# Causal masks of a diagonal block as 64 by 64 products, with the far quarter masked inside the score product

## The chip, the cores and the metric

One Trainium2 chip, one of its cores. The metric is device time in microseconds (us) of one execution of the whole program; lower is better. PE is the matrix engine (TensorE), DVE the vector engine, ACT the scalar engine, POOL GpSimd, SP the engine that issues most transfers.

## The reference

A transformer block on 32 sequences of 512 tokens and 256 channels: modulated layer norm, causal attention with 16 heads of 16 channels and a linear position bias, an output product, then a feed-forward part with ternary weights. Only the attention's scores are touched here:

```python
logits = jnp.einsum('bihd,bjhd->bhij', q, k) * scale
rel = pos[None, :] - pos[:, None]
logits = logits + SLOPES[None, :, None, None] * rel[None, None, :, :]
causal = pos[:, None] >= pos[None, :]
logits = jnp.where(causal[None, None, :, :], logits, -jnp.inf)
attn = jax.nn.softmax(logits, axis=-1)
out = jnp.einsum('bhij,bjhd->bihd', attn, v).reshape(Bc, Tc, Dc)
```

## The kernel before

The program has two phases, attention and feed-forward, the second after the first has ended. The attention goes batch by batch (32 sequences), each batch in four groups of four heads. Every engine runs its own instruction stream, written out by hand; semaphores join them, and a hardware loop runs over two batches a pass.

**Scores are computed twice.** For a softmax, first the row maxima are needed: `max_scores` (line 649) makes products with query tokens on the partitions, into the bank `mx_bank`; DVE reduces each to `row_max`, which is transposed (line 747), negated, and sent by a transfer into row 63 of the stacked queries. Then `exact_scores` (line 671) makes the products once more with key tokens on the partitions, minus the maximum, into `ex_bank`; ACT takes the exponential into `probs`, and `values` (line 708) multiplies by the values, in `pv_bank`. The two kinds are interleaved: while the maximum product of one group runs, the exact product of an earlier group stands beside it. A product sums over 63 or 64 rows: a head's stacked queries and keys (`q_st`, `k_st`) hold high and low parts of 16 channels in three of every four rows, and additive rows in the fourth (rows 3, 7, 11, ...), of which five carry the position bias; the others are zero except row 63. One head of a pair lies on partitions 0 to 63, the other on 64 to 127, so a maximum product and an exact product can use two different row halves of the array.

**Units and steps.** A group has ten units, `u` from 0 to 9, each filling one bank of 512 columns. By blocks of 128 tokens that are needed at all, a unit holds one product of 512 columns (u = 0, 1, 4, 5), two products of 256 and 384 columns in two steps (u = 2, 3, 6, 7), or two of 256 in one step (u = 8, 9). A step is written in this order: the maximum product, the exact product, the masks of the first, the masks of the second. After a step other products of PE may follow: value products after u = 1, 3, 5 and 7, transpositions, projections and the output product after others, depending on the group.

**Masks.** In each product one block of 128 by 128 (two for u = 8, 9) lies on the diagonal, where later tokens must be masked. `add_masks` (line 688) accumulates a large negative number onto it by two matmuls of the constant `masks`: for each half of 64 columns one product with 64 rows and all 128 output rows. Each stationary side is a set of unit rows that also has one row for "all later than this half", so the two matmuls cover the triangles and the quarter in which every key is later than every query. The stationary side of all score and mask products is 64 rows by 128 columns; `values` uses 128 rows by 32 columns (a head has 32 output rows), the transposition of `row_max` 128 by 16, all others 128 by 128.

Of the kernel before, what the change touches and what calls it, by code (L numbers as in the profile page):

```python
# [12 lines left out]
P = 128  # L13
T = 512
# [10 lines left out]
KH = HID // P  # L25
EPS = 1e-5
MASKED = -1e30
MASK_WIDTH = 2 * P + 64
MASK_COLS = 2 * MASK_WIDTH
MODS = 6 * C  # L30
M_ROW = 63


MISC_USES = (4, 6, 6, 4)
# [29 lines left out]
def attention_phase(nc, io, keep, ctx):  # L64
# [15 lines left out]
    def sb(name, shape, dt=F32):  # L80
        return ctx.enter_context(nc.sbuf_tensor(name, shape, dt))
# [15 lines left out]
    gate = [sb(f"gate{i}", [P, C]) for i in range(2)]  # L97
    masks = sb("masks", [P, MASK_COLS], BF16)
    half_pow = sb("half_pow", [P, NT])
# [69 lines left out]

    mask_in = attn[0][:, 1:NT, :].rearrange("p t c -> p (t c)")[:, 0:MASK_COLS]  # L170
    c_t, e_t, d_t, silu = (attn[0][:, 0, 64 * i:64 * i + KC * NB].rearrange("p (k b) -> p k b", k=KC) for i in range(4))
    w_mod = probs[0][:, 0:6, :].rearrange("p u n -> p (u n)").rearrange("p (k n) -> p k n", k=KC)
    rows = probs[1][0:NB, 0:3, :].rearrange("p u n -> p (u n)")
# [35 lines left out]
    with nc.Block() as block:  # L209
# [65 lines left out]
        def _(pool):  # L275
# [5 lines left out]
            def body(b, hb, par):  # L281
# [24 lines left out]
                for s in range(4):  # L306
                    m, mg = MAXT[s]
                    if there(b + m):
# [3 lines left out]
                        for half in range(2):  # L312
                            pool.dma_start(q_st[(par + m) % 2][M_ROW:P:64, 2 * mg + half, :].bitcast(F32),  # L313
                                           neg_max[mg % 2][8 * half:8 * half + 8, :].bitcast(F32)).then_inc(max_in[mg % 2], 16)
# [280 lines left out]
        def _(pe):  # L595
# [3 lines left out]
            for j in range(4):  # L599
                for k in range(KC):  # L600
                    ins = pe.matmul(col_ps[:, j, :], w_mod[:, k, j * P:j * P + P], silu[:, k, :],
                                    start=(k == 0), stop=(k == KC - 1))
            ins.then_inc(mod_ok, 1)
            for i in range(3):
                for k in range(KC):
                    ins = pe.matmul(row_ps[i], silu[:, k, :], w_mod[:, k, 512 * i:512 * i + 512],
                                    start=(k == 0), stop=(k == KC - 1))
# [27 lines left out]
            def max_scores(n, g, u, q, step):  # L635

                side, v, bank = u % 2, u // 2, mx_bank[u % 2]
                rows = slice(64 * side, 64 * side + M_ROW)
                if step == 0:
# [12 lines left out]
            def max_masks(u, step):  # L652
                side, v, bank = u % 2, u // 2, mx_bank[u % 2]
                at = (P, 3 * P) if v == 4 else (3 * P if v % 2 == 0 or step else 0,)
                ins = add_masks(bank, 0, side, at)
                if step == steps(u) - 1:
                    ins.then_inc(mx_ps, 1)
# [16 lines left out]
            def exact_masks(u, step):  # L674
                side, v, bank = (u + 1) % 2, u // 2, ex_bank[u % 2]
                at = (0, 2 * P) if v == 4 else (3 * P if v % 2 and step == 0 else 0,)
                ins = add_masks(bank, 1, side, at)
                if step == steps(u) - 1:
                    ins.then_inc(ex_ps, 1)

            def add_masks(bank, which, side, at):

                rows, first = slice(64 * side, 64 * side + 64), MASK_WIDTH * which
                steps_ = masks[rows, first + 2 * P:first + 2 * P + 64]
                for half in range(2):
                    rows_of = masks[rows, first + P * half:first + P * half + P]
                    for i, block in enumerate(at):
                        ins = pe.matmul(bank[:, block + 64 * half:block + 64 * half + 64], rows_of, steps_, start=False,  # L688
                                        stop=(half == 1 and i == len(at) - 1))
                return ins  # L690

            def values(n, g, q, keys):
# [591 lines left out]
def round_12(a):  # L1284

    m, e = np.frexp(a)
    return np.ldexp(np.rint(np.ldexp(m, 12)), e - 12)


def alibi_rows():  # L1290

    start = 2.0 ** (-8.0 / HEADS)
    slopes = np.asarray([start * start ** i for i in range(HEADS)], np.float32).astype(np.float64)
    pos = np.arange(T, dtype=np.float64)
    q = np.zeros((P, PAIRS, T))
    k = np.zeros((P, PAIRS, T))
    for head, slope in enumerate(slopes):
        base, pair = 64 * (head % 2), head // 2
        hi = round_12(slope)
        left = -slope * pos  # L1300
        terms = [(hi + 0 * pos, pos), (slope - hi + 0 * pos, pos)]
        for _ in range(3):
            piece = round_12(left)
            terms.append((piece, 1 + 0 * pos))
            left = left - piece
        for row, (a, b) in enumerate(terms):
            q[base + 4 * row + 3, pair], k[base + 4 * row + 3, pair] = a, b
        k[base + M_ROW, pair] = 1.0

    return tuple(np.ascontiguousarray(a[3::4].reshape(P // 4, NT, 2 * T).transpose(1, 0, 2)).reshape(P, 2 * T).astype(np.float32)  # L1310
                 for a in (q, k))


def mask_factors():

    r = np.arange(64)
    one = np.eye(64)
    late = np.where(r[None, :] > r[:, None], MASKED, 0.0)
    late[63] = MASKED
    upper, last = one.copy(), np.zeros((64, 64))  # L1320
    upper[63], last[63] = 0.0, 1.0
    parts = [upper, 0 * one, last, upper, late]
    early = np.where(r[:, None] > r[None, :], MASKED, 0.0)
    early[0] = MASKED
    lower, first = one.copy(), np.zeros((64, 64))
    lower[0], first[0] = 0.0, 1.0
    parts += [lower, first, 0 * one, lower, early]
    return np.tile(np.concatenate(parts, 1), (2, 1)).astype(np.float32)


def constants():
    q, k = alibi_rows()
    return {"q_rows": q, "k_rows": k, "mask": mask_factors(), "ident": np.eye(P, dtype=np.float32)}
# [29 lines left out]
```

## Time and profile before

| | before |
|---|---|
| median of the runs | 2757.52 us (2 runs, 2756.49 to 2758.55) |
| profiled execution | 2758.62 us |
| its span, first to last instruction | 2756.6 us |
| PE busy | 2573.9 us (93%) |
| DVE, ACT, POOL busy | 2043.5, 1454.9, 1140.1 us |
| mean granted TensorE clock | 0.964 |

The page has the busy time of each engine and the span in 40 equal slices; a digit is the busy share of a slice in tenths. The views below it group instructions by line and shape, list them in order of time, sum what an engine waited for, or cut the span into stretches. A matmul's end is modelled, so in the timeline the distance between two starts tells more than a duration. PEld is the loading of a matmul's stationary side, with its own records. The attention lasts until some 1870 us; the feed-forward fills the rest.

### The profile page before, as it was taken

To read this page: it belongs to the slowest core of one execution; us is meant where nothing else is said; L and a number is where in the kernel's file an instruction comes from. 1 tells how busy PE (TensorE), PEld (TensorE's weight loads), DVE (VectorE), ACT (ScalarE), POOL (GpSimd) and SP (SyncE) were. 2 spreads that over 40 slices of the span, in tenths; PEclk is the share of its full clock that TensorE was granted. 3 is DMA by queue.
4 is the path that set the end of the run, shared out by engine and by line. 5 is a ranking of instruction groups with operands and counts; after the bars stand their busy time and mean duration, and the time that the engine had idled before them with its cause. 6 is when DMAs were issued, how large, how long until landed. Compare 5 with 4: busy or idle time off the path is not lost. (4 is left out here: it accounts for less than half of the span.)

```text
span 2756.6 us, 70761 instructions
## 1 busy us (share of the span) xinstructions
PE 2573.9 (93%) x24622; PEld 1752.6 (64%) x24622; DVE 2043.5 (74%) x4279; ACT 1454.9 (53%) x2574; POOL 1140.1 (41%) x1301
## 2 busy tenths in 40 slices
PE   4999999999999999999999999996999999999998
PEld 2666666656565566665665666654777777777777
DVE  5677767677676676776766767656899899998996
ACT  1455555555555555555545555552555555555555
POOL 2112211122112221222112211215888888888885
PEclk7899999999999999999999999996999999999999
DMA  6233323332333333332333323313121222212221
GB/s 213 74 89 94 98 78 93 89 102 75 86 94 90 94 80 89 92 103 74 90 87 98 88 79 93 92 36 113 58 86 59 84 66 77 86 59 84 66 77 50
DMA packets 202843, 236.80 MB, mean 86 GB/s; under 512 B 38162, under 2 KB 146194, under 8 KB 202292
## 3 DMA queue, kind: packets, MB, share of 16 engines
q1 hardware_dynamic: 193348, 228.23, 29.7%
q0 software_dynamic: 9200, 4.47, 0.7%
q8 instruction: 206, 3.38, 0.5%
q14 instruction: 89, 0.73, 0.1%
HBM read 92.85 MB, written 35.85 MB: 47 GB/s over the span
## 5 line engine op out<-in xcount | busy, mean ns | idle before, releaser
L369 ACT ACTIVATE probs<-ex_bank 128x512 f32<-128x512 f32 x1280 | 743.0, 601 | 820.4 <-PE ex_bank L688 812.4
L649 PE MATMUL mx_bank<-k_st,q_st 63*128 63x256 f32 (+2 forms) x2048 | 729.4, 412 | 74.0 <-issue 44.5
L671 PE MATMUL ex_bank<-q_st,k_st 64*128 64x256 f32 (+2 forms) x2048 | 719.8, 409 | 0.8 <-ACT probs L369 0.6
L649 PEld LDWEIGHTS mx_bank<-k_st,q_st 63*128 63x128 f32 x2048 | 367.7, 190 | 274.5 <-issue 199.9
L313 POOL DMA_DIRECT2D q_st<-neg_max x256 | 141.0, 554 | 964.6 <-PE ex_bank L688 839.0
L534 DVE TENSOR_REDUCE row_max<-mx_bank 128x1 f32<-128x512 f32 x512 | 341.9, 684 | 204.9 <-PE mx_bank L688 204.5
L688 PE MATMUL mx_bank<-masks 64*128 64x64 bf16 x4096 | 432.8, 197 | 0.0
L688 PE MATMUL ex_bank<-masks 64*128 64x64 bf16 x4096 | 428.9, 196 | 0.0
L708 PE MATMUL pv_bank<-probs,v_ones 128*32 128x512 f32 (+3 forms) x4096 | 391.8, 455 | 0.1
L671 PEld LDWEIGHTS ex_bank<-q_st,k_st 64*128 64x128 f32 x2048 | 365.9, 188 | 7.8 <-ACT probs L369 3.0
L536 DVE TENSOR_REDUCE row_max<-mx_bank 128x1 f32<-128x128 f32 x512 | 147.4, 288 | 241.4 <-PE mx_bank L688 236.4
L688 PEld LDWEIGHTS mx_bank<-masks 64*128 64x128 bf16 x4096 | 219.6, 97 | 117.3 <-issue 40.5
L537 DVE TENSOR_REDUCE row_max<-mx_bank 128x1 f32<-128x384 f32 x512 | 279.6, 546 | 0.0
L1167 DVE SCALAR_TENSOR_TENSOR f_uc<-f_u,f_mm,gain 128x1024 f32<-128x1024 f32 x128 | 251.6, 1965 | 4.5
L1259 PE MATMUL down_ps<-tern,f_ulo 128*128 128x256 f32 x1024 | 251.4, 283 | 0.9 <-DVE f_y L1155 0.9
L1260 PE MATMUL down_ps<-tern,f_uhi 128*128 128x256 f32 x1024 | 251.5, 284 | 0.0
L1065 ACT ACTIVATE f_uhi<-ut_ps 128x1024 fp32r<-128x1024 f32 x128 | 131.3, 1026 | 219.3 <-PE ut_ps L1231 219.3
L688 PEld LDWEIGHTS ex_bank<-masks 64*128 64x128 bf16 x4096 | 218.0, 96 | 39.7 <-issue 19.6
L1245 PE MATMUL up_ps<-tern,f_hlo 128*128 128x512 f32 x512 | 232.7, 454 | 0.0
L1246 PE MATMUL up_ps<-tern,f_hhi 128*128 128x512 f32 x512 | 205.0, 400 | 0.0
L1259 PEld LDWEIGHTS down_ps<-tern,f_ulo 128*128 128x128 f32 x1024 | 193.6, 189 | 7.0 <-DVE f_ulo L1174 1.1
L539 DVE TENSOR_REDUCE row_max<-mx_bank 128x2 f32<-128x512 f32 x256 | 168.1, 683 | 38.5 <-PE mx_bank L688 35.5
(153 smaller groups left out, 5305.4 us busy)
## 6 DMA issues: line engine op xcount, KB each, us to landing
q_st<-dense_q_hi SPq DMA_DIRECT2D x512, 64.0 KB, 2.1
k_st<-dense_k_hi SPq DMA_DIRECT2D x512, 64.0 KB, 2.1
x<-in_x SPq DMA_DIRECT2D x32, 512.0 KB, 4.8
q_st<-dense_q_lo SPq DMA_DIRECT2D x256, 64.0 KB, 2.1
k_st<-dense_k_lo SPq DMA_DIRECT2D x256, 64.0 KB, 2.1
res<-in_x SPq DMA_DIRECT2D x32, 512.0 KB, 4.4
x_rows<-res SPq DMA_DIRECT2D x32, 512.0 KB, 3.3
f_x<-x_rows SPq DMA_DIRECT2D x32, 512.0 KB, 4.7
```

The lines of the kernel that those rows point to most:

```text
L369: act.activation(probs[g % 2][:, u, :], ex_bank[u % 2][:, :], ACT.Exp).then_inc(exp_ok, 1)
L534: ins = dve.reduce_max(out[:, v // 2, side, 3:4], bank[:, :], AX.X)
L537: ins = dve.reduce_max(out[:, v // 2, side, 2:3], bank[:, P:512], AX.X)
L649: pe.matmul(bank[:, at:at + keys], q_st[q][rows, pair, P * block_:P * block_ + P], k_st[q][rows, pair, 0:keys], start=(half == 0), stop=False)
L671: pe.matmul(bank[:, at:at + T - first], k_st[q][rows, pair, P * keys:P * keys + P], q_st[q][rows, pair, first:T], start=(half == 0), stop= ...
L688: ins = pe.matmul(bank[:, block + 64 * half:block + 64 * half + 64], rows_of, steps_, start=False, stop=(half == 1 and i == len(at) - 1))
L708: ins = pe.matmul(pv_bank[g % 2][32 * hh:32 * hh + 32, P * keys:T], v_ones[q][:, keys, HG * g + hh, :], moving, start=(keys == 0), stop=(k ...
L1167: dve.scalar_tensor_tensor(out=u_c[mt % 2][:, :], in0=u_act[mt % 2][:, :], scalar=minus_mean[mt % 2][:, 0:1], in1=gain2[:, :], op0=ALU.add ...
L1245: pe.matmul(out, h_lo[par][:, k, tok], w, start=False, stop=False)
L1246: ins = pe.matmul(out, h_hi[par][:, k, tok], w, start=False, stop=(k == KC - 1))
L1259: pe.matmul(out, u_lo[bt % 2][:, P * i:P * i + P], w, start=(i == 0), stop=False)
L1260: ins = pe.matmul(out, u_hi[bt % 2][:, P * i:P * i + P], w, start=False, stop=(i == KH - 1))
```

## The change

Four additive rows that were zero now carry, for each of the four blocks, a term that is one for queries ahead of the block's second half on one side and -2^80 for keys from there on, so the score product itself masks the quarter of a diagonal block in which every key is later. `add_masks` is left with the two triangles of 64 by 64: for each half, a product of 64 rows with a stationary side of 64 columns (the identity), into 64 output rows. The constant `masks` shrinks from 640 columns to 192. The number of mask products stays.

```diff
-MASK_WIDTH = 2 * P + 64
-MASK_COLS = 2 * MASK_WIDTH
+MASK_COLS = 3 * 64
+FUTURE = -2.0 ** 80
...
-                rows, first = slice(64 * side, 64 * side + 64), MASK_WIDTH * which
-                steps_ = masks[rows, first + 2 * P:first + 2 * P + 64]
+                rows = slice(64 * side, 64 * side + 64)
                 for half in range(2):
-                    rows_of = masks[rows, first + P * half:first + P * half + P]
-                    for i, block in enumerate(at):
-                        ins = pe.matmul(bank[:, block + 64 * half:block + 64 * half + 64], rows_of, steps_, start=False,
-                                        stop=(half == 1 and i == len(at) - 1))
+                    for block in at:
+                        ins = pe.matmul(bank[64 * half:64 * half + 64, block + 64 * half:block + 64 * half + 64], masks[rows, 0:64],
+                                        masks[rows, 64 * (1 + which):64 * (2 + which)], start=False, stop=(block == at[-1]))
...
+        for first in range(64, T, P):
+            terms.append((1.0 * (pos < first), FUTURE * (pos >= first)))
...
     r = np.arange(64)
-    one = np.eye(64)
     late = np.where(r[None, :] > r[:, None], MASKED, 0.0)
...
+    return np.tile(np.concatenate([np.eye(64), late, late.T], 1), (2, 1)).astype(np.float32)
```

The order of PE's instructions at the two steps of unit u = 2, where a score product follows the masks at once; the numbers at a row's end are output rows by columns, "x2" two alike. First of before:

```order
L649 MATMUL mx_bank<-k_st,q_st 128x256
L671 MATMUL ex_bank<-q_st,k_st 128x256
L688 MATMUL mx_bank<-masks 128x64 x2
L688 MATMUL ex_bank<-masks 128x64 x2
L649 MATMUL mx_bank<-k_st,q_st 128x384
```

and of the change:

```order
L649 MATMUL mx_bank<-k_st,q_st 128x256
L671 MATMUL ex_bank<-q_st,k_st 128x256
L686 MATMUL mx_bank<-masks 64x64 x2
L686 MATMUL ex_bank<-masks 64x64 x2
L649 MATMUL mx_bank<-k_st,q_st 128x384
```

Nothing moved; the masks have 64 output rows each in place of 128. The second place is the end of unit u = 3, where a projection of 128 rows by 128 columns (`misc`) follows the masks. Before:

```order
L649 MATMUL mx_bank<-k_st,q_st 128x384
L671 MATMUL ex_bank<-q_st,k_st 128x384
L688 MATMUL mx_bank<-masks 128x64 x2
L688 MATMUL ex_bank<-masks 128x64 x2
L778 MATMUL misc<-h_hi,w_qkv_lo 128x512
```

and of the change:

```order
L649 MATMUL mx_bank<-k_st,q_st 128x384
L671 MATMUL ex_bank<-q_st,k_st 128x384
L686 MATMUL mx_bank<-masks 64x64 x2
L686 MATMUL ex_bank<-masks 64x64 x2
L776 MATMUL misc<-h_hi,w_qkv_lo 128x512
```

Here too the sequence stays, and no other engine's order differs but for the width of the mask constant's transfer and copy in the setup.

## Rows read from the trace of the kernel before

**Rows 1.** The page: span, PE's busy time, PE's granted clock by slice.
```profile
span 2756.6 us, 70761 instructions
...
PE 2573.9 (93%) x24622; PEld 1752.6 (64%) x24622; DVE 2043.5 (74%) x4279; ACT 1454.9 (53%) x2574; POOL 1140.1 (41%) x1301
...
PEclk7899999999999999999999999996999999999999
```

**Rows 2.** Stretches: length; busy PE, PEld, DVE, ACT, POOL; clock; DMA share; GB/s.
```profile
110.00:1830.00 1720.00, 1662.30 (x19327) 1057.26 (x19328) 1203.41 (x2770) 918.78 (x1733) 387.18 (x554) 0.98 0.34 89
```

**Rows 3.** Timeline of PE: start us, us, engine, line, out<-in, shapes.
```profile
803.69 0.38 PE L649 MATMUL mx_bank<-k_st,q_st 63*128 63x256 f32 x1
...
803.92 0.20 PE L688 MATMUL mx_bank<-masks 64*128 64x64 bf16 x1
...
803.96 0.19 PE L688 MATMUL mx_bank<-masks 64*128 64x64 bf16 x1
...
803.99 0.42 PE L649 MATMUL mx_bank<-k_st,q_st 63*128 63x384 f32 x1
...
804.25 0.20 PE L688 MATMUL mx_bank<-masks 64*128 64x64 bf16 x1
...
804.29 0.19 PE L688 MATMUL mx_bank<-masks 64*128 64x64 bf16 x1
804.41 0.66 PE L756 MATMUL misc<-ident,o_sum 128*128 128x128 f32 x4
...
811.78 0.36 PE L649 MATMUL mx_bank<-k_st,q_st 63*128 63x256 f32 x1
...
811.99 0.20 PE L688 MATMUL mx_bank<-masks 64*128 64x64 bf16 x1
```

**Rows 4.** Timeline of PE, cut where the value products' passes part.
```profile
802.50 0.64 PE L708 MATMUL pv_bank<-probs,v_ones 128*32 128x512 f32 x4
...
802.95 0.61 PE L708 MATMUL pv_bank<-probs,v_ones 128*32 128x512 f32 x4
803.38 0.38 PE L747 MATMUL misc<-ident,row_max 128*16 128x128 f32 x2
...
805.72 0.53 PE L708 MATMUL pv_bank<-probs,v_ones 128*32 128x384 f32 x4
...
806.07 0.51 PE L708 MATMUL pv_bank<-probs,v_ones 128*32 128x384 f32 x4
806.50 0.50 PE L778 MATMUL misc<-h_hi,w_qkv_lo 128*128 128x512 f32 x1
```

**Rows 5.** Groups by line and shape: count, busy us, mean ns, idle before.
```profile
L708 PE MATMUL pv_bank<-probs,v_ones 128*32 128x384 f32 x1024 | 109.1, 498 | 0.0
...
L649 PEld LDWEIGHTS mx_bank<-k_st,q_st 63*128 63x128 f32 x2048 | 367.7, 190 | 274.5 <-issue 199.9 <-DVE row_max L534 32.3 <-DVE row_max L537 15.4
...
L688 PEld LDWEIGHTS mx_bank<-masks 64*128 64x128 bf16 x4096 | 219.6, 97 | 117.3 <-issue 40.5
...
L747 PEld LDWEIGHTS misc<-ident,row_max 128*16 128x16 f32 x256 | 23.5, 101 | 98.6 <-issue 61.6 <-DVE row_max L534 33.2 <-DVE res L585 3.6
```

**Rows 6.** Waits from 300 to 1600 us: who for whom, us, times, longest.
```profile
PE mx_bank L649 <- issue: 41.0, 11, 4.0
...
PEld mx_bank L649 <- DVE row_max L534: 13.0, 47, 0.4
PEld mx_bank L649 <- DVE row_max L537: 9.6, 49, 0.2
...
PEld mx_bank L649 <- DVE row_max L539: 4.1, 12, 0.3
```

**Rows 7.** A stretch (columns as in rows 2), and PE's timeline in it.
```profile
385.00:388.50 3.50, 3.50 (x24) 1.40 (x16) 1.17 (x4) 0.57 (x2) 0.01 (x1) 0.50 0.74 201
...
387.06 0.58 PE L649 MATMUL mx_bank<-k_st,q_st 63*128 63x256 f32 x1
...
387.59 0.67 PE L649 MATMUL mx_bank<-k_st,q_st 63*128 63x384 f32 x1
```

More of the change, by code:

```diff
@@ L1316, in mask_factors @@
     r = np.arange(64)
-    one = np.eye(64)
     late = np.where(r[None, :] > r[:, None], MASKED, 0.0)
[L1319 to L1328, printed above, removed]
+    return np.tile(np.concatenate([np.eye(64), late, late.T], 1), (2, 1)).astype(np.float32)
 def constants():
```

## Prediction

> **What bounds the kernel now.** I read the page first. PE is busy for 93% of the span, and the slices show 9 tenths or more in nearly every one of the first 25 and a granted clock near full [rows 1]. Then the table of stretches: from 110 to 1830 us, where the attention runs batch after batch, PE is busy 1662.30 of 1720 us at a mean clock of 0.98, DVE 1203, ACT 919 [rows 2]. So PE's own sequence sets the time there. Busy time is no price, though: the matmuls overlap, and two row halves of the array work at once (a maximum product in one, an exact product in the other). What counts is the distance from one start to the next, so I went on to PE's timeline.
>
> There a step is: a score product per row half, two mask products per row half, the next step [rows 3]. With 256 columns the step that starts at 803.69 reaches its first mask at 803.92, its second at 803.96, and the next score product starts at 803.99: 0.23, then 0.07 us. The next step (384 columns) has its last mask at 804.29, and a transposition of 128 rows by 128 columns follows at 804.41. So from the last mask to the next product it is 0.03 us where a score product follows and 0.12 us where something of another tile shape does; from the first mask it is 0.07 and 0.16 us. **A change of tile shape costs 0.09 us.** A score product that follows masks directly reaches its own mask in 0.21 us (811.78 to 811.99), against 0.23 after another shape: 0.02 us more on entry.
>
> Does a change of the column width alone count? The value products (128 rows, 32 columns) answer it [rows 4]. Each group runs in two passes of four. From pass to pass it is 0.35 us (805.72 to 806.07), from the second pass to the projection of 128 by 128 it is 0.43 us (806.07 to 806.50): 0.08 us more, with the same 128 rows on both sides. The other group goes on to the transposition of row maxima, 16 columns wide, which fits the same strips of 32: 0.45 us from pass to pass, 0.43 us to that product, nothing extra. So a width other than the one before costs as much as other rows do.
>
> **The change, part by part.** The count of mask products stays (4096 for the maxima and as many for the exact scores, [rows 5]), and so do their 64 streamed columns, their order, every wait and every other engine's work. What changes is the stationary side: 64 columns in place of 128, so each mask product uses a quarter of the array, and the two halves of a block lie side by side.
>
> The steps: a group of heads has 14 of them (ten units, four of which have two steps), a batch 56, the kernel 1792. In the code, something other than a score product follows 25 of the 56 (5, 7, 6 and 7 in the four groups); 31 are followed by the next score product at once.
>
> 1. *Into the masks.* Score products stay 64 rows by 128 columns, masks become 64 by 64: a new change of shape in every step. I take 0.09 us, between 0 (if 64 wide inside 128 is no other shape) and 0.12 (the whole way out of the masks, streaming included).
>
> The Trainium skill's page TensorEngine Tiling (Array Packing), Key Properties, says that changing the tiling mode, not just the tile, drains TensorE, and its list of configurations has 64×128 and 64×64 as two modes. By it the shapes of this change are a drain each way in every step; the 0.08 us at the value products agrees with it for another pair, and no row of before shows this pair. Without a drain the sum would be that of the first rival.
>
> 2. *The masks themselves.* Today they cost 0.07 us to the next score product or 0.16 us to another shape. After the change all four quarters are separate, like the four strips of a value pass, which start together (four end within 0.53 us where one takes 0.50 [rows 4, 5]). I take 0.02 us for their starts. The weight load is no longer covered, since a load waits for the change of shape as the products do. Loads take 190 ns for 128 columns of four bytes and 101 for 16, which is 0.8 ns per column, so about 51 ns for 64 columns (an estimate from these two); the bf16 load of 128 columns takes only 97 [rows 5], so it is a faster kind. With the last mask's 0.12 us: 0.05 + 0.02 + 0.12 = 0.19 us from the first mask to whatever follows. Lower bound: the load stays as quick as now (0.01): 0.15. Upper bound: the two halves one behind the other, each with a load of 0.11 us (0.8 ns times 128 and a start): 0.37. The value passes run side by side, so I stay near the lower.
>
> The same skill's page TensorE: Matmul & The Clock Gate, Weight-path perf modes, has the fast load on when there are 128 weights of a type other than FP32. By it a load of 64 columns is a plain one, 64 divided by 1.2 or 53 ns as an estimate; keeping the fast load would bring the sum down to that of the lower bound.
>
> 3. *Out of the masks.* Where a score product follows, this is a new change (in the 0.19); where another shape follows, it was paid already. The score product then enters as after any other shape: 0.02.
>
> So a step followed by a score product grows by 0.09 + (0.19 − 0.07) + 0.02 = 0.23 us, and there are 31 × 32 = 992: 228 us. A step followed by another shape grows by 0.09 + (0.19 − 0.16) = 0.12 us, 800 of them: 96 us. Together 324 us.
>
> 4. *What takes some of it back.* PE's score loads wait for DVE's maxima 13.0 + 9.6 + 4.1 = 26.7 us in 1300 us [rows 6], some 35 us over 1720; a slower PE arrives later and waits less. Half of that, 18 us, comes off (bounds 0 and 35). The pause at the end of each loop pass, 41.0 us in 11 waits that end by nothing the profile shows [rows 6], belongs to no mask and stays.
>
> 5. *Nothing.* The quarters in which every key lies in the future now get their large negative number from four more filled rows of the score product. Those rows were streamed before, as zeros, by the same transfers; the product's length is its columns. The mask constant and its copy in the setup shrink, once. The second phase starts when the first has ended and only moves.
>
> Sum: 324 − 18 = 306. The profiled execution took 2758.62 us, 2.0 more than its span; 2758.6 + 306 = 3064.6. It lies 1.1 above the median of 2757.52, so 3064 us.
>
> **Rivals.**
> *No change of shape is felt between 64×128 and 64×64* (10%). For: same rows, and the narrow tile lies inside the wide one. Against: 32 to 128 wide costs 0.08 us. Then from the first mask to a score product it is 0.01 or 0.05 for the load, 0.02 for the starts and 0.03: 0.06 to 0.10 against 0.07, and about as much as now to another shape. 1792 × (−0.01 to +0.03) gives 2740 to 2811 us.
> *Faster* (3%). No drain, the loads hidden, and the four quarters as one: the first mask to the next score product falls from 0.07 to the 0.03 that one mask takes now. 0.04 × 1792 is 72 us, so 2686 us. It needs more than 0.031 us a step to pass 2%; any drain above 0.01 us each way ends it. The Trainium skill's page TensorEngine Tiling (Array Packing), Theoretical Speedup, offers up to twice for each small dimension, which would be this case; no row of before shows 64 by 64.
> *Only one way costs* (8%): into the masks, the narrower width, is free and the way back is not. Then 992 × 0.14 + 800 × 0.03 = 163, less 9: about 2910 us. Against: the value products pay on their way in and out alike.
> *The clock falls* (7%). PE streams a smaller share of the time, and its granted clock was 0.50 from 385 to 388.5 us, after one of the loop's pauses, while score products, masks and a value group ran [rows 7]. There a 256-column step took 0.53 us (387.06 to 387.59) against 0.30 (803.69 to 803.99). If a quarter of the 1720 us ran so, it would be 430 × 0.77, 330 us more: near 3400. Against: pauses at changes of shape, under 0.2 us each, stand all over the attention now, and its mean clock is 0.98 [rows 2].
>
> **How the numbers follow.** My forecast, shape changes paid both ways, has 72%. Its own range, from the bounds, is 2945 (a quick load, 0.08 per change, all waits given back) to 3230 (half of the way to the upper bound of the masks). To hold 8 in 10, I take in part of the one-way case below and a partial fall of the clock above: 2890 to 3300 us. Two per cent, 55 us, is about what a measurement of this kernel tells from no change. Faster by more: 3%. Within: 9%, the first rival but for its upper edge. Slower: 88%.
>
> **What would show it.** In the timeline after, a 256-column step should go from about 0.30 to about 0.51 us: score to first mask 0.21 to 0.23 becomes 0.32, first mask to the next score product 0.07 becomes 0.19, and the four masks of a step start within 0.02 us. A batch grows by nearly 10 us, all of it in the attention; the second phase keeps its length. ACT and DVE wait longer for PE, and PE less for DVE. The mask load's mean tells term 2: near 140 ns for a plain load, near 97 for a quick one. The forecast is wrong if score to first mask keeps its 0.21 us (no change of shape), if the masks start one behind the other, or if the granted clock in the attention drops below 0.9.

## The result and the profile after

The changed kernel takes 3057.16 us (median of 2 runs, 3051.97 and 3062.36) against 2757.52: slower, ratio 1.109 with an interval of 1.106 to 1.112. The forecast was 3064. The profiled execution took 3051.97 us, 293 us more than that of before. That the sum came this close is luck in part: one of its terms was too large, and another, the clock, stood at nothing; the rows below show both.

The page of the changed kernel: span, busy time by engine, PE's slices and granted clock (its busy digits are tenths of a slice).

```profile
span 3049.9 us, 70761 instructions
...
PE 2882.4 (95%) x24622; PEld 1809.9 (59%) x24622; DVE 2059.9 (68%) x4279; ACT 1475.8 (48%) x2574; POOL 1139.5 (37%) x1301
...
PEclk7899999797989999989999889998699999999999
```

PE has as many instructions as in [rows 1] and is busy longer; DVE's and ACT's busy time moved by at most 21 us. New are the sevens and eights in the clock, where before had nines. The stretches say the same of the attention alone (columns as in [rows 2]): the mean clock is 0.93, where it was 0.98.

```profile
110.00:2120.00 2010.00, 1963.34 (x19473) 1118.45 (x19472) 1221.28 (x2787) 945.78 (x1746) 389.23 (x558) 0.93 0.28 76
...
2190.00:3049.90 859.90, 802.88 (x4604) 621.61 (x4604) 757.96 (x1316) 495.45 (x768) 717.30 (x698) 0.99 0.23 70
```

The second phase fills some 860 us as before. The loss lies in the attention, and there PE's timeline shows the steps. This is the changed kernel at full clock (start, duration, engine, line); masks are line 686 now.

```profile
879.63 0.38 PE L649 MATMUL mx_bank<-k_st,q_st 63*128 63x256 f32 x1
...
879.95 0.22 PE L686 MATMUL mx_bank<-masks 64*64 64x64 bf16 x2
...
880.10 0.44 PE L649 MATMUL mx_bank<-k_st,q_st 63*128 63x384 f32 x1
...
880.62 0.38 PE L649 MATMUL mx_bank<-k_st,q_st 63*128 63x256 f32 x1
...
880.94 0.22 PE L686 MATMUL mx_bank<-masks 64*64 64x64 bf16 x2
...
881.09 0.44 PE L649 MATMUL mx_bank<-k_st,q_st 63*128 63x384 f32 x1
...
881.46 0.22 PE L686 MATMUL mx_bank<-masks 64*64 64x64 bf16 x2
881.47 0.22 PE L686 MATMUL ex_bank<-masks 64*64 64x64 bf16 x2
881.61 0.43 PE L706 MATMUL pv_bank<-probs,v_ones 128*32 128x128 f32 x8
...
883.58 0.38 PE L649 MATMUL mx_bank<-k_st,q_st 63*128 63x256 f32 x1
...
884.21 0.38 PE L649 MATMUL mx_bank<-k_st,q_st 63*128 63x256 f32 x1
```

Read beside [rows 3]:

| | before | after |
|---|---|---|
| 256-column score to its first mask, behind masks | 0.21 | 0.32 |
| the same, behind another shape | 0.23 | 0.32 |
| first mask to the next score product | 0.07 | 0.15 |
| first mask to another shape | 0.16 | 0.15 |
| 256-column step followed by a score product | 0.28 to 0.30 | 0.47 |
| 384-column step followed by another shape | 0.42 | 0.52 |

Two things are to be seen. Between a score product and its first mask there are now 0.09 us more at either place, and 0.02 more where the product follows masks. The loads of the stationary sides wait as well. First two of before, then two of the change:

```profile
803.91 0.09 PEld L688 LDWEIGHTS mx_bank<-masks 64*128 64x128 bf16 x1
...
803.96 0.19 PEld L649 LDWEIGHTS mx_bank<-k_st,q_st 63*128 63x128 f32 x1
```

```profile
880.94 0.11 PEld L686 LDWEIGHTS mx_bank<-masks 64*64 64x64 bf16 x2
...
881.09 0.18 PEld L649 LDWEIGHTS mx_bank<-k_st,q_st 63*128 63x128 f32 x1
```

The first mask load starts 0.22 us behind the score product's start before (803.69 in [rows 3]) and 0.32 us behind it now; the load for the next score product, which started 0.03 us ahead of its product (803.99), now starts with it. So the added time stands ahead of the loads, and is not a longer load. The second thing: the masks no longer queue. Both of a bank stand in one row (x2, 0.22 us from the first start to the last end, against 0.20 for one in [rows 3]); the exact scores' masks start 0.01 us behind. The units with two products in one step (u = 8, 9) lose less: 883.58 to 884.21 is 0.63 us, where before it was 0.56:

```profile
377.86 0.38 PE L649 MATMUL mx_bank<-k_st,q_st 63*128 63x256 f32 x1
...
378.42 0.38 PE L649 MATMUL mx_bank<-k_st,q_st 63*128 63x256 f32 x1
```

(These two rows are of before.) The other two terms of the sum have their rows too: the mask loads, and PE's waits for DVE from 300 to 1600 us, both of the changed kernel.

```profile
L686 PEld LDWEIGHTS mx_bank<-masks 64*64 64x64 bf16 x4096 | 203.1, 105 | 345.2 <-issue 253.2
```

```profile
PEld mx_bank L649 <- DVE row_max L539: 4.2, 15, 0.3
PEld mx_bank L649 <- DVE row_max L537: 2.8, 13, 0.3
PEld mx_bank L649 <- DVE row_max L534: 1.9, 9, 0.2
```

A load of 64 bf16 columns has a mean of 105 ns; I had worked out about 140. The waits went from 26.7 us [rows 6] to 8.9.

**The clock.** Where the hardware loop jumps back, PE pauses as before. What follows is new. First one pass of the loop before, by the first score product of each pass (the mark at the end is the pause), then two passes in the changed kernel, and the stretches behind two of the pauses:

```profile
608.37 0.79 PE L649 MATMUL mx_bank<-k_st,q_st 63*128 63x512 f32 x1 [3.27 <-issue]
...
721.04 0.79 PE L649 MATMUL mx_bank<-k_st,q_st 63*128 63x512 f32 x1 [3.53 <-issue]
```

```profile
691.12 0.79 PE L649 MATMUL mx_bank<-k_st,q_st 63*128 63x512 f32 x1 [3.75 <-issue]
...
827.75 0.79 PE L649 MATMUL mx_bank<-k_st,q_st 63*128 63x512 f32 x1 [3.60 <-issue]
...
1217.23 0.79 PE L649 MATMUL mx_bank<-k_st,q_st 63*128 63x512 f32 x1 [3.27 <-issue]
...
1343.02 0.79 PE L649 MATMUL mx_bank<-k_st,q_st 63*128 63x512 f32 x1 [3.81 <-issue]
```

```profile
690.40:724.50 34.10, 33.38 (x208) 16.04 (x208) 13.99 (x32) 10.08 (x17) 7.27 (x10) 0.50 0.18 51
...
687.00:722.00 35.00, 31.25 (x214) 14.73 (x211) 15.10 (x34) 11.63 (x20) 10.38 (x14) 0.55 0.21 60
722.00:757.00 35.00, 35.00 (x336) 20.68 (x335) 21.08 (x45) 15.91 (x29) 2.15 (x4) 0.96 0.26 67
...
1213.80:1220.60 6.80, 3.54 (x28) 1.49 (x28) 3.79 (x7) 2.54 (x5) 5.41 (x8) 0.67 0.63 188
1220.60:1255.00 34.40, 34.40 (x346) 18.63 (x341) 21.02 (x49) 16.85 (x30) 5.88 (x8) 0.97 0.15 42
```

The pass of before takes 112.7 us. The pass from 1217.23 takes 125.8 us: the clock is at its upper level (2.4 GHz) a few microseconds after the pause. The pass from 691.12 takes 136.6 us: the granted clock stays at the lower level (0.5, which is 1.2 GHz) for some 34 us, through a whole group of score, mask and value products and a run of projections, and rises at 724.5. The same projection just before and just after:

```profile
723.55 0.63 PE L778 MATMUL misc<-h_hi,w_qkv_hi 128*128 128x512 f32 x1
...
726.60 0.40 PE L778 MATMUL misc<-h_hi,w_qkv_hi 128*128 128x512 f32 x1
```

Of the twelve pauses five are followed by 34 us at the lower level, six by 7 us and one by 10. The eleven passes from pause to pause take 125 to 127 us (six) or 136 to 138 us (five), together some 65 us more than eleven of the shortest. The work behind each pause is the same and the pauses differ little (3.4 to 3.8 us ahead of the long stretches, 3.2 to 3.6 ahead of the others); why some passes stay low and others don't, no run here shows.

In the kernel before, such a stretch was over after some 7 us (the middle of this one stands in [rows 7]):

```profile
381.60:385.00 3.40, 2.02 (x16) 1.73 (x20) 1.25 (x3) 0.66 (x2) 3.03 (x5) 0.52 0.35 85
...
388.50:392.00 3.50, 3.50 (x45) 1.73 (x44) 2.71 (x8) 2.07 (x4) 1.16 (x2) 0.99 0.81 274
```

So the change costs time twice: in each step, and through the clock, behind some of the pauses above all.

### The profile page after: what moved, and what is told of

Read it like the earlier page. It is cut to its first block and busy times, and to the rows that moved or that the text cites. A ratio compares the mean times of both kernels' runs of the same rounds, so it can differ in the third digit from the quotient of the medians.

```text
span 3049.9 us, 70761 instructions
## 1 busy us (share of the span) xinstructions
PE 2882.4 (95%) x24622; PEld 1809.9 (59%) x24622; DVE 2059.9 (68%) x4279; ACT 1475.8 (48%) x2574; POOL 1139.5 (37%) x1301
## 5 line engine op out<-in xcount | busy, mean ns | idle before, releaser
L369 ACT ACTIVATE probs<-ex_bank 128x512 f32<-128x512 f32 x1280 | 761.5, 599 | 1090.2 <-PE ex_bank L686 1083.5
L649 PE MATMUL mx_bank<-k_st,q_st 63*128 63x256 f32 (+2 forms) x2048 | 844.7, 433 | 62.9 <-issue 41.9
L671 PE MATMUL ex_bank<-q_st,k_st 64*128 64x256 f32 (+2 forms) x2048 | 845.7, 433 | 0.2 <-ACT probs L369 0.2
L649 PEld LDWEIGHTS mx_bank<-k_st,q_st 63*128 63x128 f32 x2048 | 375.1, 193 | 306.6 <-issue 221.7
L706 PE MATMUL pv_bank<-probs,v_ones 128*32 128x512 f32 (+3 forms) x4096 | 419.6, 484 | 0.0
L686 PEld LDWEIGHTS mx_bank<-masks 64*64 64x64 bf16 x4096 | 203.1, 105 | 345.2 <-issue 253.2
L686 PE MATMUL ex_bank<-masks 64*64 64x64 bf16 x4096 | 404.7, 214 | 0.0
L686 PE MATMUL mx_bank<-masks 64*64 64x64 bf16 x4096 | 404.5, 214 | 0.0
L671 PEld LDWEIGHTS ex_bank<-q_st,k_st 64*128 64x128 f32 x2048 | 375.7, 193 | 8.4 <-ACT probs L369 3.5
L686 PEld LDWEIGHTS ex_bank<-masks 64*64 64x64 bf16 x4096 | 203.2, 105 | 8.5 <-issue 8.5
```

The costliest lines, as they stand in the source:

```text
L369: act.activation(probs[g % 2][:, u, :], ex_bank[u % 2][:, :], ACT.Exp).then_inc(exp_ok, 1)
L649: pe.matmul(bank[:, at:at + keys], q_st[q][rows, pair, P * block_:P * block_ + P], k_st[q][rows, pair, 0:keys], start=(half == 0), stop=False)
L671: pe.matmul(bank[:, at:at + T - first], k_st[q][rows, pair, P * keys:P * keys + P], q_st[q][rows, pair, first:T], start=(half == 0), stop= ...
L686: ins = pe.matmul(bank[64 * half:64 * half + 64, block + 64 * half:block + 64 * half + 64], masks[rows, 0:64], masks[rows, 64 * (1 + which ...
L706: ins = pe.matmul(pv_bank[g % 2][32 * hh:32 * hh + 32, P * keys:T], v_ones[q][:, keys, HG * g + hh, :], moving, start=(keys == 0), stop=(k ...
```

## The experiments

**Only the tile shape undone.** The far quarter stays in the score product; the two triangles get a stationary side of 128 columns, half of it zeros.

```diff
-ins = pe.matmul(bank[64 * half:64 * half + 64, block + 64 * half:block + 64 * half + 64], masks[rows, 0:64],
-                masks[rows, 64 * (1 + which):64 * (2 + which)], start=False, stop=(block == at[-1]))
+ins = pe.matmul(bank[:, block + 64 * half:block + 64 * half + 64], masks[rows, 64 - 64 * half:192 - 64 * half],
+                masks[rows, 64 * (3 + which):64 * (4 + which)], start=False, stop=(half == 1 and block == at[-1]))
...
-    return np.tile(np.concatenate([np.eye(64), late, late.T], 1), (2, 1)).astype(np.float32)
+    return np.tile(np.concatenate([0 * late, np.eye(64), 0 * late, late, late.T], 1), (2, 1)).astype(np.float32)
```

> The triangles of the change, with the far quarter still masked inside the score product, but each mask product has a stationary side of 128 columns again (the identity beside 64 columns of zeros), so every score and mask product has the shape 64 by 128. Theory (changes of tile shape cost the time): back to 2757 us within 15; score to first mask 0.21 to 0.23 us, first mask to the next score product 0.07, the four masks of a step start over 0.04 us. Rival (the filled rows or the different mask data cost it): near 3050 us.

Measured: 2759.09 us, ratio to before 1.0001 (0.9992 to 1.0011). Its timeline has the steps of before again:

```profile
804.08 0.38 PE L649 MATMUL mx_bank<-k_st,q_st 63*128 63x256 f32 x1
...
804.31 0.20 PE L686 MATMUL mx_bank<-masks 64*128 64x64 bf16 x1
...
804.35 0.19 PE L686 MATMUL mx_bank<-masks 64*128 64x64 bf16 x1
...
804.38 0.42 PE L649 MATMUL mx_bank<-k_st,q_st 63*128 63x384 f32 x1
```

0.23 and 0.07 us. Behind all twelve pauses the clock is back after 7 us. The filled rows, the other mask data and the smaller constant cost nothing that shows; the whole 300 us hang on the shape 64 by 64.

**Narrow masks for the exact scores alone** (`which` is 1 there), on top of the kernel above.

```diff
+if which:
+    ins = pe.matmul(bank[64 * half:64 * half + 64, block + 64 * half:block + 64 * half + 64], masks[rows, 64:128],
+                    masks[rows, 64 * (3 + which):64 * (4 + which)], start=False, stop=(block == at[-1]))
+    continue
 ins = pe.matmul(bank[:, block + 64 * half:block + 64 * half + 64], masks[rows, 64 - 64 * half:192 - 64 * half],
```

> Only the exact scores' masks are 64 by 64; those of the maxima are 64 by 128, and stand ahead of the narrow ones in every step. Theory (a change of shape holds up the whole array, both row halves): still two changes in every step, 3020 to 3060 us. Rival (each row half pays for its own narrow products): half of the 300 us, about 2905 us.

Measured: 3165.59 us, ratio 1.148 (1.145 to 1.150). Half of the narrow products, and slower than with all of them: the rival's 2905 is far off, and my 3020 to 3060 is missed too. A step in its timeline:

```profile
883.26 0.50 PE L671 MATMUL ex_bank<-q_st,k_st 64*128 64x512 f32 x1
883.60 0.23 PE L690 MATMUL mx_bank<-masks 64*128 64x64 bf16 x2
883.76 0.22 PE L687 MATMUL ex_bank<-masks 64*64 64x64 bf16 x2
883.91 0.50 PE L649 MATMUL mx_bank<-k_st,q_st 63*128 63x512 f32 x1
```

The way into the wide masks costs nothing extra (0.34 us for 512 columns), but from the wide masks to the narrow ones it is 0.16 us and from those to the next score product 0.15: two changes a step, as the theory has it. What I left out is that the two kinds of masks, which otherwise run side by side in the two row halves, now stand one behind the other: the step takes 0.65 us (883.26 to 883.91), where with all masks narrow such a step takes 0.58 to 0.59. The narrow products use only the other row half, and still wait for the wide ones: a change of shape holds up the whole array.

**Narrow masks only where another shape follows anyway** (the last steps of units 1, 3, 5, 7): `add_masks` gets one more argument, which chooses the narrow form of the diff above.

```diff
-ins = add_masks(bank, 0, side, at)
+ins = add_masks(bank, 0, side, at, u in (1, 3, 5, 7) and step == steps(u) - 1)
...
-ins = add_masks(bank, 1, side, at)
+ins = add_masks(bank, 1, side, at, u in (1, 3, 5, 7) and step == steps(u) - 1)
```

> Narrow masks only in the last steps of units 1, 3, 5 and 7, behind which the value products (128 by 32) follow anyway: 512 of 1792 steps. Theory (one new change in each of them, 0.09 us, less 0.01 for the quicker mask group): 512 x 0.08 = 41 us, near 2798 us. Rival (each narrow step costs the same share of the 300 us): 512 of 1792, 86 us, near 2843 us.

Measured: 2800.17 us, ratio 1.017 (1.014 to 1.020; the four runs lie between 2797 and 2814). That is 42 us for 512 steps, 0.08 us each, and the rival's 2843 is ruled out. So it is not the narrow step as such that costs, but each change of shape that was not there.

**The changed kernel with the loop written out.**

```diff
-for b in range(start, FIRST):
-    body(b, b // 2, b % 2)
-with eng.Fori(0, (LAST - FIRST) // 2) as i:
-    for par in range(2):
-        body(i * 2 + (FIRST + par), i + FIRST // 2, par)
-for b in range(LAST, NB + 2):
+for b in range(start, NB + 2):
     body(b, b // 2, b % 2)
```

> The changed kernel with the attention's loop written out, so there is no jump back after every second batch, where PE pauses 3.4 to 4.0 us and behind which the granted clock was 0.5 for 7 or for 34 us. Theory (the long stretches of the low clock follow from the pause, since the sparser steps bring it back late): clock near 1.0 in the attention, some 50 us of pauses and some 85 us of low clock gone: near 2920 us. Rival (the sparse steps pull the clock down by themselves): low stretches stay, only the pauses go, near 3000 us. Third way (a program without a loop waits for its instructions elsewhere): pauses come back in other places.

Measured: 2925.91 us, ratio 1.061 (1.059 to 1.063), against the forecast 2920. The same steps, with no pause to start from, keep the clock up (stretch of this kernel, columns as before):

```profile
110.00:2000.00 1890.00, 1881.09 (x19520) 1089.84 (x19520) 1220.12 (x2787) 947.33 (x1754) 390.79 (x558) 0.99 0.30 81
```

Nor did pauses come up elsewhere. So as long as products for the maxima and exact products run side by side, the sparser steps hardly pull the clock down from its upper level (behind the start four dips of 3.4 us remain, the last at 430.8 us); what they fail at is bringing it back after a pause.

At the attention's end it is otherwise. There the exact products of the last 28 steps run alone. These are that stretch before, in the changed kernel, and in the changed kernel written out:

```profile
1827.80:1846.10 18.30, 17.49 (x176) 9.97 (x175) 2.37 (x7) 12.42 (x24) 1.85 (x3) 1.00 0.05 15
```

```profile
2105.60:2141.60 36.00, 35.86 (x175) 16.42 (x175) 2.55 (x8) 13.20 (x23) 1.12 (x2) 0.52 0.01 1
```

```profile
1976.30:2012.70 36.40, 36.25 (x175) 16.57 (x176) 2.62 (x8) 13.30 (x24) 1.12 (x2) 0.51 0.00 1
```

With narrow masks the clock falls to its lower level here while PE is busy all the time, with or without the loop. The stretch takes some 18 us more; 28 steps at 0.19 us would be 5, so some 13 us of it are the clock's (an estimate from these rows).

**The kernel before with the loop written out**, the same edit.

> The kernel before with the attention's loop written out, the counterpart of the changed kernel written out in the same way. Theory: the 12 pauses of some 3.9 us behind every second batch go (47 us), and the 12 stretches of low clock of 6.8 us that begin in them (some 5.3 us of work each at a bit over half the pace, 29 us): near 2682 us. The changed kernel written out took 2926 us, so the changes of shape alone would be some 244 us, and 56 of the 300 us would be clock. If the low clock plays no part in the difference, this kernel takes 2926 - 300 = 2626 us.

Measured: 2693.99 us, ratio 0.977 (0.976 to 0.979), 12 us above the forecast. Between the two kernels without a loop lie 2925.91 − 2693.99 = 232 us; with the loop it is 300. The difference, 68 us (56 were expected), is what the clock behind the pauses took in the changed kernel beyond what it takes in the kernel before; the 65 us of the passes above say the same. With no part for the clock it would have been 2626 us; the four runs lie between 2689 and 2699. The 63 us that before itself gains are pauses and low clock that were there all along.

**One mask product per block, 64 by 128.** With the shape kept, products can still be saved: each of the 64 rows covers two places of the diagonal, 64 apart, with powers of two, so that a later key always gets a large negative number and an earlier one almost none.

```diff
+passed = (pos > r) * 1.0 + (pos > r + 64) * 1.0
+early, late = np.exp2(-60.0 * passed), -np.exp2(60.0 * passed - 30.0)
...
-    for i, block in enumerate(at):
-        ins = pe.matmul(bank[:, block + 64 * half:block + 64 * half + 64], rows_of, steps_, start=False,
-                        stop=(half == 1 and i == len(at) - 1))
+for block in at:
+    ins = pe.matmul(bank[:, block:block + P], masks[rows, P * which:P * which + P],
+                    masks[rows, P - P * which:2 * P - P * which], start=False, stop=(block == at[-1]))
```

> The kernel before, with one mask product per diagonal block in place of two: 64 rows, each of which covers two places of the diagonal (64 apart) by powers of two that grow by 2 to the 60 at each, 128 columns stationary and 128 streamed. The shape stays 64 by 128. Theory: one load and 53 ns of stream in place of two loads and 27 ns twice, and the next score load starts one product earlier: first mask to the next score product from 0.07 to some 0.04 us, to another shape from 0.16 to 0.15; 864 x 0.03 + 672 x 0.01 is 33 us, near 2725 us. Rival (the columns count, not the products): the same 0.07 us and 2757 us.

Measured: 2741.93 us, ratio 0.9945 (0.9928 to 0.9961): faster by 15 us, about half of what I expected, under 2% but clear of the spread of the runs. Its timeline:

```profile
807.63 0.23 PE L684 MATMUL mx_bank<-masks 64*128 64x128 bf16 x1
...
807.67 0.41 PE L648 MATMUL mx_bank<-k_st,q_st 63*128 63x384 f32 x1
...
809.31 0.23 PE L684 MATMUL mx_bank<-masks 64*128 64x128 bf16 x1
...
809.47 0.85 PE L704 MATMUL pv_bank<-probs,v_ones 128*32 128x384 f32 x8
```

To the next score product it is 0.04 us as forecast (864 steps, 26 us). To another shape it stays at 0.16, and nothing is gained. The profiled execution, the fastest of four, took 2735.74 us, 22 us under; why the other three gain only 12 to 17 us stays open.

**Both: one product, and no loop.**

> Both at once: one mask product per block, and the attention's loop written out. If the two gains are apart, 33 us under the kernel before written out: near 2650 us. Rival (a faster PE waits more for DVE's maxima): a gain of the single product of under 15 us here.

Measured: 2669.97 us, ratio 0.968 (0.966 to 0.970), 20 us above the forecast and 24 us under the kernel before written out, where I expected 33. The rival, a gain under 15 us, is not borne out. It is the fastest version here, 87 us under the kernel before.

## Why the prediction came out as it did

*What bounds the kernel*: right. PE's start-to-start distances in the attention decided it, at either clock; the second phase only moved.

*Term 1, into the masks*: right, 0.09 us a step, with 0.02 for the entry. That 64 wide inside 128 is another shape was the open question, and the run with wide masks answers it. The Trainium skill's page TensorEngine Tiling (Array Packing), Key Properties, says that changing the mode and not just the tile drains the engine; the 0.09 us into the masks agrees, and in the run with narrow exact masks the wait reaches across the row halves. That what is waited for is a drain, the rows don't show; they show that the loads wait too.

*Term 2, the masks themselves*: the price failed. I had 0.19 us from the first mask to what follows; it is 0.15. The four quarters start within 0.01 us, not 0.02, and the load has a mean of 105 ns, not some 140: my line through loads of four-byte columns overrates two-byte ones. The Trainium skill's page TensorE: Matmul & The Clock Gate, Weight-path perf modes, would have a load of 64 columns lose the fast kind. By the rate in the same page's section LDWEIGHTS, columns divided by 1.2, such a load is 53 ns as an estimate. The mean rose by 8 ns against the 128-column load (97 to 105), so here the measurement decides, and the loss is small. I also priced units 8 and 9 like the rest, though their four masks a bank gain from running side by side: 0.07 us a step. With the measured rows the steps give 864 × 0.19 + 672 × 0.08 + 256 × 0.07 = 236 us (the 0.02 for an entry booked with the step in front), where I had 324.

*Term 3, out of the masks*: right where another shape follows (nothing new: 0.16 became 0.15), and a new change where a score product follows (0.07 became 0.15).

*Term 4, waits given back*: 18 us; the rows give (26.7 − 8.9) in 1300 us, 24 us over 1750.

*What was left out*: the clock. It stood as a rival with 7% and with a price in full; instead a part of it came on top of the forecast, 68 us by the pair without a loop. I had seen the row for it [rows 7], and argued from the short pauses of a step that it would stay up. While both kinds of products run, the runs bear that out. But the question was also how fast it comes back after a long pause: with wide masks it was back after 7 us each time, with the sparser steps after up to 34. And at the attention's end, where the exact products run alone, the narrow masks let it fall with no pause, for another 13 us or so.

236 − 24 + 68 + 13 is 293 us, where 293 to 300 were measured; the sum of 306 was near it only because 88 us too much in the steps stood against some 81 us of clock that were missing.

*The range*: its own lower bound does not come out of the terms. They give 992 × 0.18 + 800 × 0.07 − 35 = 200 us, so 2957 us and not 2945.

*The rivals*: no felt change of shape, only one way, and faster are ruled out by the timeline and the run with wide masks. The falling clock was right in kind for a part of the time: 0.93 in the attention, and not a quarter of it at 0.5.

## What to carry to other kernels

Before a matmul is made narrower, look at what stands in front of and behind it: a new tile shape in a stream of another one costs here 0.09 us on the way in and 0.08 on the way out, more than the 0.04 us that a mask product takes from its start to the next one's. Keep one shape through a loop, if need be by filling the stationary side with zeros, which cost nothing. And price the clock by what follows each long pause, and by the thinnest stretch, not by the mean: in this kernel the thinner work behind a pause kept the lower clock longer.

## What the runs showed of the hardware

- A stationary side of 64 by 64 between products of 64 by 128 costs 0.09 us on the way in, and on the way out 0.08 us more from the first mask to the next score product (0.07 to 0.15), though the masks no longer queue. It holds for both row halves: a narrow product in one row half waits for a wide one in the other (883.60 to 883.76 in the run with narrow exact masks).
- Four products of 64 by 64 in the four quarters do run side by side: their starts lie within 0.01 us, and from the first of them to the next product of another shape it is 0.15 us.
- After pauses of 3.2 to 4.0 us the granted clock stayed at 0.5 for 7 us in the denser kernel, and in the sparser one for 7 to 10 us (seven times) or 34 us (five times). Without pauses the sparser one ran at 0.99.
- Where exact products with narrow masks ran alone, the granted clock was 0.52 over 36 us, though PE was busy for 35.86 of them; with 128-column masks it was 1.00 in the same stretch.
